# Other orders of the steps of all five engines, in the loop and in its first and last rounds

## What was changed

The strings of all engines are replaced; no stage, tile, semaphore or bank is touched. In the loop the letters are the same in number for every engine. TensorE's logits of stage B (its fifth B) now come before the first product of D (its second D), the transposes for D's last layer (the fifth D) come before the fourth A and eighth B, and the eighth and ninth C stand together ahead of the eighth A. The other engines' strings move by a place or a few. The spare steps F go from 42 to 34 in HEAD and from 31 to 54 in TAIL.

```diff
--- before.py
+++ after.py
@@ -35,27 +35,27 @@
 
 
 HEAD = {
-    "pe": "SFFFFFFFFFAFAFFFFFFFFFFFFFFFFAAFFFAFFAAAAAAAAFABBABBAFFFBBBFAAFBBBAFXAAAAAABAAFBBBBAABCACCCBCCBAAFXABBCBACABACACCXAAAAFCXFA",
-    "dve": "SSSAAASAASAAASAAAAAAABAABABBBABBSAAAAAAAABASABABABBBBABBCBBBABXASBACBCCAABCCCACBAXABBBABBACXAXBAABAABCCCAC",
-    "act": "ASAAAASAASASAAXAAAAAAAAXAASAXBBBABBABAABAAAAABAABAAAAAAABBABBAXBCBABCSCCAABAAAABCAAABBCCACBACCAAABAAACA",
-    "pool": "SAAAAAXAAABBABXBAAAABAAABCBCBAAAAAXCX",
-    "sp": "SSXSXSXSXXABXBAXCAX",
+    "pe": "SFFFFFFFFFXAFFAAFAFFAFFFAAAAAAAXABAFFFBBBAFBFABBFAFABBBXAFAABAAAAFAAABFACBBBFFFBCABCCBCCAFACBBXABFFAACCAAAABCCAACFA",
+    "dve": "SSAXAXXSASAAAASAASAAAAAAABSBABABBABBAXABAAABABABABABBAABABSCBBABBSAABACBBCCCAACCCAAAABAABBABCABAABCCCBACBB",
+    "act": "SXAAAAAAAASAASAAAAAAAAASSBBBAABABABAABAAABAAAXBAAABASAAABAABBBACBBCACCABAABAACAAACBAABCCACAAACBAAACXXAB",
+    "pool": "SAXAAAAAXABABABBAAAAABABCXABCBAAXAACA",
+    "sp": "ASSXXASXSSXXBBAXCXX",
 }
 
 ORDER = {
-    "pe": "BABBDBCADBCDXCDBCBCACABCDBBDABDAACACACCAADAADCA",
-    "dve": "DCBABADBBDXBADDDBBDCCCCAACCBCAABBBDDABABDADABDACAABADCCCDCDBDA",
-    "act": "XBADBBCABDCBAACCBDABAADCABBADADCDAABCCCDAACAAAAAACBD",
-    "pool": "XACBBABBDCDAAAACA",
-    "sp": "BACXXD",
+    "pe": "BABBDBCABDCDCDBCBCACCDABBBDABXDAACCAACCAADAADCA",
+    "dve": "DCABBADBBDBDADDBBDCCCCAACCCBAABBDBDABABDADACDABAABADCCCDCADBDX",
+    "act": "ABDBBCABDCBACCBADABDAACBABCADDAADABCCDACACAAAAABCDAX",
+    "pool": "AXBBCABBDDCAAAACA",
+    "sp": "AXBXCD",
 }
 
 TAIL = {
-    "pe": "BABBDCBACBCDDDBCBACADCBDABBACAABAADACCAACCDBCDFBBCDBCBDCDCBDCCBFDCDFBBBDFFFCCBCDCDFCFFFFCFFFDCCCDCCDDDDFCCCDFCCFFCDDFFDFDADDFFFFFDDFDFFFFDD",
-    "dve": "DCABBABDDBABDDBDBDCAACCCABACCACABBABADADABBDDCADBABCDCDCBDCDCDBBBDBDBDDDCDCBBCCCCCBDDDDBBBDCBBBDCBCBCDDCCDDDCCDDDCDCDCCACDCDDDCDCDCDCDDDDDDDDDDDDDDDDDD",
-    "act": "DBACBBABCDBAACCBADDAABDDAACAABBAABADAACCCDCACABACDBCDBBBBDCCCDBDBDCDBBCADDCCCCBBCCDCDCCDDCCDDDCCDCCDCDDDDDDDDDD",
-    "pool": "ABACBDBBCAAADABBACCBDCBDCCCDDCDD",
-    "sp": "CBDBCCDDAD",
+    "pe": "BABBDBDBADDCBCCABCDACCCDABDBBAAAABAACCCAACDBCDBBCBDCCCBDDDCBCBFDBDBBFCDFCFBCFFCCFDFFFDCFFFFCFFFDCCCDDCDCFFFFFFCFFFFFFFDFFDCCFCCDCDDAFFFFDFDDDFFFFFFDFDFDFFFFFDFDFF",
+    "dve": "DDDDBCBABBABADDDBABACCCCAACBCACDADBABABDBDAAABDCABCCBDCBDCDCDDBBDBDBDDBDCCBBDCCCCCBDDBDBBDBDBCDBDBCDCBCDCCDDDDCCCCDDCDCCCDDDDCDCDCDCDDADDDDDDDDDDDDDDDD",
+    "act": "BDABBBDACBACCDBAACDAADABADCCABABDAAADCCBAACACAABCCDBBBCDCBCDBDBBDCDDBBDCCDCBCCBDCCDCCCDCCDDDCCDCCDDCDDDDDDADDDD",
+    "pool": "ABCABBDDBCAAAABCCBBDDCBCCCDDACDD",
+    "sp": "BCBACDCDDD",
 }
```

## The computation

```python
x = layernorm(x + L0(x, adj))   # 4-head graph attention, ELU, 1-head graph attention, ELU, FFN, norm
x = layernorm(x + L1(x, adj))   # 8-head dot-product attention under the mask adj == 0
x = layernorm(x + L2(x, adj))   # deg * (x Wi + b) + adj @ (x Wj)
x = layernorm(x + L3(x, adj))   # single-head graph attention with 128 outputs, joined to its own h
```

## Where the time went without the edit

| what | before |
|---|---|
| median of three runs | 1361.58 us |
| profiled execution, its own time | 1363.11 us |
| its span in the profile | 1361.3 us |
| TensorE matmul busy | 1268.1 us (93%) |
| VectorE busy | 1115.4 us (82%) |
| ScalarE busy | 882.2 us (65%) |
| GpSimd busy | 558.6 us (41%) |
| granted TensorE clock, mean | 0.990 |

### Its profile

One profiled execution on the slowest core, in us unless ns is written; L12 is line 12 of the kernel. 1 busy time (PEld: TensorE's weight loads), 2 busy tenths in 40 slices (PEclk: granted clock), 3 DMA queues, 4 the chain that ended last, 5 costly groups with the idle time before them and its releaser, 6 DMA issues. The chain is left out here.

```text
span 1361.3 us, 39402 instructions
## 1 busy us (share of the span) xinstructions
PE 1268.1 (93%) x13786; PEld 1170.9 (86%) x13786; DVE 1115.4 (82%) x2781; ACT 882.2 (65%) x2695; POOL 558.6 (41%) x507
## 2 busy tenths in 40 slices
PE   7887999999999999999999999999999999998876
PEld 5676889999898999998989999999899999998764
DVE  6357788888988888889888888898888888986764
ACT  3445766766677667766776767667767676676532
POOL 3223444444434444444344444443444444433320
PEclk9899999999999999999999999999999999999989
DMA  7111111111111111110111111111111111010000
GB/s 191 32 31 29 29 42 37 32 32 41 29 40 42 42 35 34 31 42 27 42 42 42 34 35 31 42 27 42 42 42 31 38 31 42 27 43 20 21 13 16
DMA packets 58767, 51.99 MB, mean 38 GB/s; under 512 B 4625, under 2 KB 58449, under 8 KB 58737
## 3 DMA queue, kind: packets, MB, share of 16 engines
q1 hardware_dynamic: 58242, 50.88, 13.1%
q0 software_dynamic: 496, 0.73, 0.3%
HBM read 39.01 MB, written 8.39 MB: 35 GB/s over the span
## 5 line engine op out<-in xcount | busy, mean ns | idle before, releaser
L541 POOL TENSOR_TENSOR heads_lo<-work,heads_hi 128x512 fp32r<-128x512 f32 x128 | 169.3, 1333 | 193.8 <-ACT heads_hi L686 193.4
L897 DVE TENSOR_SCALAR work<-work 128x256 f32<-128x256 f32 x256 | 167.8, 706 | 4.7 <-ACT work L694 2.7
L1139 PE MATMUL psum<-share,w_heads_hi 128*128 128x256 f32 x512 | 157.7, 308 | 6.7 <-DVE share L945 4.2
L1139 PE MATMUL psum<-w_out_hi,heads_hi 128*128 128x258 f32 x512 | 150.3, 294 | 3.7 <-POOL heads_lo L541 3.7
L1140 PE MATMUL psum<-w_out_lo,heads_hi 128*128 128x258 f32 x512 | 145.1, 283 | 0.0
L1141 PE MATMUL psum<-w_out_hi,heads_lo 128*128 128x258 f32 x512 | 144.5, 282 | 0.0
L1140 PE MATMUL psum<-share,w_heads_hi 128*128 128x256 f32 x512 | 144.5, 282 | 0.0
L1141 PE MATMUL psum<-share,w_heads_lo 128*128 128x256 f32 x512 | 144.5, 282 | 0.0
L677 ACT ACTIVATE work<-psum 128x512 f32<-128x512 f32 x128 | 76.0, 594 | 73.4 <-PE psum L1141 73.4
L883 DVE BATCH_NORM_STATS2 work<-work 128x6 f32<-128x256 f32 x320 | 119.1, 414 | 3.2
L692 ACT ACTIVATE work<-work,eps 128x2 f32<-128x2 f32 x160 | 46.5, 291 | 98.9 <-DVE work L888 98.9
(11 more groups left out here) (211 smaller groups left out, 4547.8 us busy)
## 6 DMA issues: line engine op xcount, KB each, us to landing
work<-x_dram SPq DMA_DIRECT2D x64, 256.0 KB, 2.8
work<-xT_dram SPq DMA_DIRECT2D x32, 256.0 KB, 2.7
x_swapped<-x_dram SPq DMA_DIRECT2D x64, 128.0 KB, 3.0
out_dram<-work SPq DMA_DIRECT2D x32, 256.0 KB, 2.2
qkv<-qkv SPq DMA_DIRECT2D x64, 64.0 KB, 2.1
work<-w_heads_dram SPq DMA_DIRECT2D x4, 256.0 KB, 4.0
qkv<-w_out_dram SPq DMA_DIRECT2D x1, 1024.0 KB, 8.6
work<-w_dram SPq DMA_DIRECT2D x2, 256.0 KB, 5.0
```

What stands on the lines that cost most here:

```text
L541: po.tensor_tensor(ht[1][:, C * h:C * h + C, :], hf[h % 2], ht[0][:, C * h:C * h + C, :].bitcast(F32), ALU.subtract).then_inc(ht_lo, 1)
L897: add[t](ve.tensor_scalar(dst[:, t, :], src[:, t, :], mv[:, t, 0:1], rs[:, t, 0:1], ALU.subtract, ALU.mult))
L1139: te.matmul(out, lhs[0], rhs[0], start=start, stop=False)
```

## Forecast, written ahead of the run

TensorE was taken to pace the loop, chains through VectorE and ScalarE the first and last rounds. From 1361.6 us, 1 (loop), 2 (start) and 1 (end) came off, giving 1357.6; predicted 1357.5 us, between 1345 and 1368.

## On the chip

Slower: a run takes 3.7% more time than it did.

The new kernel takes 1410.65 us (median of four runs, 1409.82 to 1413.33) against 1360.88 us for the kernel before: 1.0366 times as long, with a 95% interval of 1.0353 to 1.0379. Its profiled execution has a span of 1408.3 us. It is slower by 50 us, where 1357.5 us had been forecast.

The account below looks back on a forecast made before the run.

Parts of the forecast that it names:

- TensorE sets the pace of the loop: Loop: TensorE waits 4.8 us and 1.2 us over five rounds of about 40 us, and for nothing else.
- A round holds at most 1.2 us to win: Loop: TensorE's two waits, 0.96 and 0.24 us a round, cap the gain at 34 us over 28 rounds.
- the wait of 0.96 us for the hidden layer stays: Loop: TensorE's wait for the hidden layer's low half stays, as the same two steps still lie between the FFN products.
- The shorter wait, 0.24 us for the transposed probabilities: Loop: may shrink, as D's transposes now precede A's product; 0.04 us a round put down, 1 us in all.
- The other swaps only move steps that nothing waits for: Loop: swaps beyond those touching TensorE's two waits add nothing to the 1 us put down for the loop.
- The loop's term: Loop: 0.04 us a round won, 1 us in all.
- The start wins 2 us: First rounds: eight fewer spare steps take out 5 us of TensorE work, 2 us of it counted on the path.
- The end wins 1 us: Last rounds: 23 more spare steps add 14 us, nearly all in idle time; reordered steps win 1 us net.
- The granted clock: Last stretch: the clock of 0.89 may rise, helping little where TensorE waits anyway.
- The way to the other side: Half the end's 14 us spare work plus a new 0.1 us loop wait gives 1370 us; slower by over 0.2%: 0.24.

## Afterwards

### Why the prediction was wrong

The main cause, first. The forecast was 1357.5 us, the new kernel took 1410.65 us, and nearly all of the loss lies in the loop. In the new loop order GpSimd's subtraction for the first head starts 0.2 us earlier against VectorE's work and comes in between two short VectorE scalings from SBUF to SBUF, the second of which is then held until GpSimd's 1.4 us are over. The two take 802 instead of 281 ns on the mean; VectorE comes 1.0 us late to the next head, meets GpSimd's next subtraction there and is held once more (632 instead of 419 ns on the mean of four). The scaled probabilities and the heads come late to TensorE (its weight loads wait 33.7 us for them in 25 rounds; the kernel before doesn't have these waits), and each of 27 rounds takes 40.6 instead of 38.9 us: 46 of the 47 us by which the spans differ. It is shown from two sides: with one wait added to GpSimd, so that it starts after those scalings, and all new orders kept, the kernel took 1363.4 us, ratio 1.0024 to the kernel before; and with one pair of TensorE's steps swapped back, which takes the 0.2 us away, 1372.8 us. In both, the two scalings took 280 and 281 ns again, and the waits for them and for the heads were gone from the loop.

A third scaling, of stage B's probabilities, is held in the new kernel too (783 instead of 283 ns), by an addition whose place in GpSimd's own order changed. With that order put back alone it took 522 ns and the kernel 1410.4 us, so shortening this one alone wins nothing. With the added wait it took 576 ns; whether that helped beside the other two isn't shown.

Where the 0.2 us come from: the new order lets TensorE make the two transposes of stage C's probabilities back to back. ScalarE copies their results without a gap (1.07 instead of 1.26 us for the two), rounds the first head 0.2 us sooner, and GpSimd follows at once. An engine with slack got its input sooner, and that made the kernel slower.

Point by point:

- *TensorE sets the pace of the loop.* Right for the kernel before. In the new one its matmuls leave 2.0 us of a round idle instead of 1.3 us; the rest of the 1.7 us lies in gaps that overlapping matmuls cover.
- *A round holds at most 1.2 us to win, and the wait of 0.96 us for the hidden layer stays.* Right: 4.7 us in five rounds after, 4.8 us before.
- *The shorter wait, 0.24 us for the transposed probabilities, may shrink a little.* It went, and a new one of 0.34 us a round came in front of D's transposes. With the wait added to GpSimd that new one is still there and the round is as short as before, so the change of these two waits costs nothing there.
- *The other swaps only move steps that nothing waits for, so the loop changes by 1 us.* This is the step that failed. Whether something waits for a step was read from the waits; that the length of a VectorE instruction depends on what GpSimd does at that moment was not. The trace of the kernel before had it in view: VectorE's scaling with 256 columns (L897, the end of the norms) took 744 ns on the mean between 200 and 1200 us, but 401 ns at the least, 415 ns in the median and 1392 ns at the most, while the one with 512 columns (L952) took 419 ns on the mean. Size doesn't explain that; a collision does (four L897 in a row took 4.05 us there beside three GpSimd operations, two free ones 0.73 us). The loop's term was put at -1 us and measured at +46 us.
- *The start wins 2 us.* Not shown. What lies ahead of the first store in the loop was 2.1 us shorter (176.1 instead of 178.2 us), but the spread is as large: the old start took 173.8 us in the trace of the old kernel with only GpSimd's loop order new, and the new start 174.3 to 177.3 us in the traces of the other kernels.
- *The end wins 1 us, the added spare work hidden in idle time.* Wrong: the end was 2.9 us longer (136.0 instead of 133.1 us; 136.0 to 138.8 us in all traces with the new end, 133.1 and 135.4 us with the old one). The spare matmuls behind the last loop round rose from 62 to 108 and their busy time from 18.3 to 29.6 us; how much of the longer end is theirs and how much the reordered steps' isn't split. With only the first and last rounds new the kernel took 1365.35 us against 1363.21 us, so together they cost 2 us where 3 us were to be won. The granted clock behind the last loop round did rise, from 0.96 to 0.99, and the end was longer all the same.
- *The way to the other side: spare work at the end and a new wait of 0.1 us a round, 1370 us.* The direction was right and it named the loop, but with no reason for the new wait and far too small: the loop's new cost is 1.7 us a round. At 1370 us it also lay outside the stated range, which ended at 1368 us.

Two things stay open. In the kernel before, GpSimd's new loop order alone costs 10.6 us (1373.8 us), 0.4 us a round; its trace shows TensorE waiting 0.2 us a round for GpSimd's scaling of stage C's probabilities, which that order sets one step later, and the rest isn't explained. And 12 us remain with TensorE's pair swapped back: that kernel has rounds of 39.2 us, 0.3 us longer than with the added wait. With TensorE's whole loop order put back and the other engines' new ones kept the kernel took 1394.3 us, though the two small scalings were back at 283 ns: the orders of the engines have to fit one another, and here TensorE waited 1.7 us a round for the hidden layer instead of 1.0.

### What to carry to other kernels

Before engine orders are changed, list the pairs of a VectorE SBUF-to-SBUF scaling or copy and a GpSimd operation that run within a few tenths of a microsecond of each other: each has an order that can flip. A flip held VectorE here for 0.9 to 1.0 us of GpSimd's 1.3, and not each hold costs time: one scaling stayed at 576 instead of 283 ns in the kernel with the added wait, and its rounds were as short as before. The sign to look for is an instruction whose longest time is far from its median (401, 415 and 1392 ns at the least, median and most), or whose mean doesn't go with its size. Where GpSimd has slack, let it wait for VectorE's short instruction: here a semaphore wait that holds GpSimd back by about 0.6 us a round won 47 us.

### What the runs showed of the hardware

A VectorE scaling from SBUF to SBUF and a GpSimd operation don't overlap here. When GpSimd's starts first, VectorE's is held until its end: the pair of L1110 takes 0.48 us alone and 1.51 us with GpSimd's L541 between, and it ends 0.09 us behind L541's end. The pair of L1110 is two scalings of 128x128 elements, L541 a GpSimd subtraction of 128x512. GpSimd is held as well, by 0.12 to 0.14 us (L541 lasts 1.41 to 1.43 us behind L1110 and 1.29 us where nothing of VectorE is in its way). VectorE instructions that read PSUM weren't held: in the timeline of the kernel before, L957, which reads PSUM, starts at 672.30 beside L541 (672.11 to 673.54) and takes its usual 0.68 us.

The Trainium skill states this in "SBUF — State Buffer", section "Who interferes with whom": VectorE and GpSimd share a pair of SBUF ports, a `tensor_scalar` in a two-port mode takes the pair, and whichever of the two issues first has it for its whole instruction while the other is blocked. The traces agree that one blocks the other, with 802 against 281 ns; that these scalings run in such a mode no trace shows. By that rule L1110 would be lengthened by up to the 1.3 us that L541 lasts alone, and its pair is lengthened by 1.03 us.

What was not expected is how little decides: 0.2 us on ScalarE, a lead that a wait view doesn't show at all, moves a kernel of 1361 us by 3.7%, in every round of the loop (40.3 to 40.9 us each, 38.9 to 39.0 before).
